# A recurrent scan on VectorE: another order of a step's nine operations, and other gaps for glue

### Which function is being tuned?

```python
def step(S, inp):
    logits_t, k_t, v_t, beta_t, q_t = inp
    ...
    kn = k_t / (jnp.linalg.norm(k_t, axis=-1, keepdims=True) + 1e-06)
    retrieved = jnp.einsum('bnij,bnj->bni', S, kn)
    delta = v_t - retrieved
    outer = delta[..., :, None] * kn[..., None, :]
    S_upd = jnp.tanh(beta_t[..., None] * S + outer)
    w = uw[..., None, None]
    S_new = (1.0 - w) * S + w * S_upd
    Sq = jnp.einsum('bnij,bj->bni', S_new, q_t)
    ...
```

### What does the change do?

On VectorE the step's nine operations get another order. With g the step, 0 and 1 the halves and (0), (1), (2) the gaps:

- before: product 0, sum with the decayed state 1 of step g-1, retrieve 0, (0), outer product 0, blend 1 of step g-1, (1), product 1, (2), retrieve 1, blend 0, outer product 1
- after: (0), product 0, blend 1 of step g-1, retrieve 0, product 1, outer product 0, retrieve 1, (1), outer product 1, (2), sum with the decayed state 1 of step g, blend 0

On ScalarE the two tanhs of a step follow each other, then the two keeps of the next step; its glue stands behind them. The lists of TensorE and GpSimd stay as they are.

```diff
@@ -968,20 +968,18 @@
             nc.scalar.activation(warm[:, :], halves[:, 0:1], ACT.Gelu)
             for k in TURNS:
                 for p in range(CH):
+                    if (k, p) == (0, 0):
+                        keep(0, 0, 0)
+                        keep(1, 0, 0)
+                    act_between(p, k)
                     if real(k):
                         v = k * CH + p + 1
-                        if v > 1:
-                            squash(1, v - 1)
-                        else:
-                            keep(0, 0, 0)
-                    act_between(p, k)
-                    if real(k):
                         squash(0, v)
-                        keep(1, k, p)
+                        squash(1, v)
                         if v < T:
                             keep(0, *divmod(v, CH))
+                            keep(1, *divmod(v, CH))
             a, b, c, d = LAST
-            squash(1, T)
             gelu1_last(b)
             x1_norm_last(c)
             copy_x1nT_last(c)
@@ -1396,27 +1394,25 @@
             for k in TURNS:
                 for p in range(CH):
                     g = k * CH + p
+                    dve_between(p, 0, k)
                     if real(k):
                         if p == 0:
                             dve.wait_ge(filled, k + 1)
                             dve.wait_ge(kn_banked, k + 1)
                         product(0, k, p)
                         if g:
-                            add_decayed(g - 1)
+                            blend(1, g - 1)
                         retrieve(0, k, p)
-                    dve_between(p, 0, k)
-                    if real(k):
+                        product(1, k, p)
                         outer_product(0, g)
-                        if g:
-                            blend(1, g - 1)
+                        retrieve(1, k, p)
                     dve_between(p, 1, k)
                     if real(k):
-                        product(1, k, p)
+                        outer_product(1, g)
                     dve_between(p, 2, k)
                     if real(k):
-                        retrieve(1, k, p)
+                        add_decayed(g)
                         blend(0, g)
-                        outer_product(1, g)
 
             def norm_row(n, src, ready, count, c):
                 norm_stats(n, 0, src, ready, count)
@@ -1429,7 +1425,6 @@
                     gate_product(m, 1, c)
 
             a, b, c, d = LAST
-            add_decayed(T - 1)
             blend(1, T - 1)
             norm_row(NORM_X1, x1[:, c % X1R], x1_ready, c + 1, c)
             sum_level(0, 0, N // 4, 0)
```

### What does the profiler show before the change?

One profiled execution on the slowest core, in us unless ns is written; L12 is line 12 of the kernel. 1 busy time (PEld: TensorE's weight loads), 2 busy tenths in 40 slices (PEclk: granted clock), 3 DMA queues, 4 the chain that ended last, 5 costly groups with the idle time before them and its releaser, 6 DMA issues.

```text
span 1248.9 us, 28622 instructions
## 1 busy us (share of the span) xinstructions
PE 960.5 (77%) x7090; PEld 840.2 (67%) x7090; DVE 1206.5 (97%) x6192; ACT 860.2 (69%) x2792; POOL 1004.8 (80%) x2107
## 2 busy tenths in 40 slices
PE   5777777777777777777777777787777777777887
PEld 4667666666666666666766666676666666666777
DVE  5999999999999999999999999999999999999992
ACT  4676677777777777777777777777777777776652
POOL 4799888888888888888888888888888888888772
PEclk9999999999999999999999999999999999999999
DMA  3411111111111101111101111101111111111000
GB/s 70 152 32 31 32 35 32 23 23 36 34 37 36 22 20 37 33 36 36 24 20 35 35 35 37 27 19 31 35 35 37 36 20 22 35 31 34 7 6 9
DMA packets 162005, 41.47 MB, mean 33 GB/s; under 512 B 134192, under 2 KB 151856, under 8 KB 161840
## 3 DMA queue, kind: packets, MB, share of 16 engines
q1 hardware_dynamic: 161568, 39.61, 14.4%
q10 hardware_dynamic: 272, 0.03, 0.0%
HBM read 28.46 MB, written 9.11 MB: 30 GB/s over the span
## 4 chain that ended last, share of the span: by engine, by line
DVE 89%; issue 8%; POOL 1%; PE 1%; DMA 1%; ACT 0%; SPq 0%; POOLq 0%; ACTq 0%
DVE S L1042 20%; DVE Pk L1011 20%; DVE delta L1017 17%; DVE PS L1025 10%; DVE PS L1033 8%; DVE cst L1106 3%; DVE gate_t L1123 2%; DVE shift L1114 1%; DVE cmv L1110 1%; DVE bo L1061 1%; DVE PS L1054 1%; DVE ss L1143 1%; DVE xpT L1133 1%; DVE usum_e L1223 1%; DVE sq_t L1088 0%
## 5 line engine op out<-in xcount | busy, mean ns | idle before, releaser
L510 POOL TENSOR_TENSOR bS<-S,vb_ring 128x96 f32<-128x96 f32 x1022 | 414.7, 406 | 191.7 <-DVE S L1042 189.6
L697 ACT ACTIVATE G<-S,r_ring 128x96 f32<-128x96 f32 (+1 forms) x1024 | 406.5, 397 | 74.1 <-DVE S L1042 10.4
L702 ACT ACTIVATE PS<-PS 128x96 f32<-128x96 f32 (+1 forms) x1024 | 267.8, 262 | 267.8 <-DVE PS L1033 133.1
L1469 PE MATMUL PS<-bS,ident 128*128 128x96 f32 x1024 | 236.2, 312 | 237.9 <-DVE PS L1025 234.7
L501 POOL TENSOR_TENSOR Pq<-S,q_ring 128x256 f32<-128x256 f32 x512 | 376.8, 736 | 0.7 <-DVE S L1042 0.7
L1469 PEld LDWEIGHTS PS<-bS,ident 128*128 128x128 f32 x1024 | 152.3, 188 | 332.3 <-DVE PS L1025 330.7
L1042 DVE SCALAR_TENSOR_TENSOR S<-PS,r_ring,G 128x96 f32<-128x96 f32 (+1 forms) x1024 | 349.6, 341 | 1.0 <-ACT PS L702 1.0
L1025 DVE TENSOR_TENSOR PS<-delta,PS 128x96 f32<-128x96 f32 (+1 forms) x1024 | 293.5, 287 | 1.1
L1480 PE MATMUL PS<-Pq,ident 128*128 128x128 f32 x1984 | 269.6, 279 | 30.6 <-POOL Pq L501 30.6
L1011 DVE TENSOR_TENSOR Pk<-S,PS 128x96 f32<-128x96 f32 (+1 forms) x1024 | 286.8, 280 | 4.9 <-POOL Pk L491 3.1
L1017 DVE TENSOR_REDUCE delta<-Pk 128x3 f32<-128x99 f32 (+1 forms) x1024 | 287.7, 281 | 1.3
(11 more groups left out here) (136 smaller groups left out, 1188.2 us busy)
## 6 DMA issues: line engine op xcount, KB each, us to landing
q_ring<-q_scratch SPq DMA_DIRECT2D x32, 256.0 KB
kn_ring<-kn_scratch SPq DMA_DIRECT2D x32, 256.0 KB, 2.9
vb_scratch<-vb_st SPq DMA_DIRECT2D x31, 128.0 KB, 4.9
vb_ring<-vb_scratch SPq DMA_DIRECT2D x31, 128.0 KB, 2.1
bo_own<-bo SPq DMA_DIRECT2D x248, 8.0 KB, 1.8
x_in<-x_dram SPq DMA_DIRECT2D x32, 64.0 KB
kn_scratch<-kn_st SPq DMA_DIRECT2D x126, 16.0 KB
out_dram<-o_st SPq DMA_DIRECT2D x31, 64.0 KB
```

Source lines behind the costliest of these rows:

```text
L510: nc.gpsimd.tensor_tensor(bS[:, HALF[h]], S[:, (g - 1) % SR, HALF[h]], vb_ring[:, c % 2, 1, HALF[h], s].unsqueeze(2).to_broadcast([P, ROWS ...
L697: nc.scalar.activation(G[:, HALF[h]], S[:, (g - 1) % SR, HALF[h]], ACT.Copy, scale=r_ring[:, c % 2, 1, s:s + 1]).then_inc(G_ready[h], 1)
L702: nc.scalar.activation(U[h], pre[h], ACT.Tanh).then_inc(U_ready[h], 1)
L1469: nc.tensor.matmul(PS[:, A, 0:ROWS[0] * N], ident[:, :], bS[:, HALF[0]].rearrange("p i j -> p (i j)"), start=False, stop=True, skip_group_ ...
```

### How long did it take before?

| | before |
|---|---|
| time, median of 3 runs | 1252.46 us (1251.0 to 1253.49) |
| profiled execution: time, span | 1250.66 us, 1248.9 us |
| VectorE (DVE) busy | 1206.5 us, 97% of the span |
| GpSimd (POOL) busy | 1004.8 us, 80% |
| TensorE (PE) busy | 960.5 us, 77% |
| ScalarE (ACT) busy | 860.2 us, 69% |
| chain that ended last | DVE 89%, issue 8%, the rest 1% each or less |

### Faster or slower?

The kernel now needs 5.5% more time.

The changed kernel takes 1320.7 us (median, 1320.2 to 1320.93) against 1252.53 us before: a ratio of 1.055, 95% interval 1.0538 to 1.0562, 68 us slower. It lies above the forecast range (1265 to 1298 us).

What follows compares the result with a forecast made beforehand. VectorE, busy 97% of the span, was taken to bound the kernel; with the bare step kept, waits of 12.0 + 17.3 = 29.3 us on top of 1252.53 us gave 1282 us, 8 times in 10 between 1265 and 1298 us.

Steps and rivals of the forecast that it cites:

- The bare step: VectorE's step between outer products of half 0: three dependent pairs in either order, so within 0.02 us of 2.32 us.
- Statistics of two norms in the moved gap 0: Two glue operations there read fresh TensorE results; VectorE waits 0.40 and 0.64 us, in 30 and 27 turns: 29.3 us.
- the start of half 0's blend: On VectorE, estimated from spacings at about 1.13 us after outer product 0, just as its tanh is ready.
- The signal from TensorE: Time for TensorE's signal to reach the waiting VectorE, taken as 0.06 us within the waits of 0.40 and 0.64 us.
- What counts is gap 0.: Gap 0 moves from behind retrieve 0 to ahead of product 0; its glue comes at 1.36 instead of about 2.2 us.

### Why was the prediction wrong?

The direction was right, the size was less than half: a slowdown of 29 us was forecast, 68 us were measured. **The main cause of the slowdown is that small glue operations of gap 1 (slot 1 of a step) now run beside GpSimd's S\*q (line 501: uscale, `over` and lgap of the router) or its decayed state of half 1 (line 510: the router's first count and lexp) and are held until that operation ends.** With all of them but lexp moved to other gaps, the kernel took 1294.09 us instead of 1320.7; with the statistics of two norms moved as well, 1264.86 us; with these statistics moved and the small operations left, 1310.37 us. So the held operations are worth 27 us while the statistics wait and 45.5 us once they don't; about 7 us of the latter is what TensorE's lower clock took from the kernel with the statistics alone moved (0.24 us a turn at two steps).

- *The bare step keeps its 2.32 us, since three dependent pairs are left in either order.* This held. Steps without contended glue take 2.32 to 2.36 us after, and with both causes removed a turn takes 37.49 us against 37.15 us before, 0.02 us a step.
- *Statistics of two norms in the moved gap 0 wait 0.40 and 0.64 us for TensorE, 29.3 us in all.* Mechanism and size held, but only where nothing hides these waits. With the stretched operations moved away, the statistics start 0.61 us (projection) and 0.83 us (down projection) after the start of the blend of half 0, where an operation that waits for nothing starts 0.22 us after it: 0.39 us in 31 turns and 0.61 us in 27, 28.6 us. Moving the statistics of that kernel too took off 29.2 us, of which the two steps with the waits make about 25 us by the step lengths. In the changed kernel itself the second wait costs only 0.27 us, because the stretched `over` of the same step comes ahead of it, and taking the two waits away alone gave 10 us. The forecast put the start of half 0's blend 1.13 us after the outer product of half 0 (its four terms add up to 1.14); it measured 1.12 us (687.99 to 689.11). The signal from TensorE, put at 0.06 us, measured 0.04 us (689.68, the end of the projection, to 689.72).
- *"What counts is gap 0."* This is the step that failed: it put the cost of gap 1 at nothing. The forecast took the glue in the gaps at the durations of the kernel before and looked only at the gap whose place among VectorE's operations moves most. Gap 1 keeps its distance from the outer product of half 0 (0.46 us before, 0.40 us after), but blend 1 now stands ahead of that outer product, and blend 1 is what lets GpSimd start. Before, none of these operations ran beside S\*q, and uscale ran while GpSimd waited for blend 1; after, they start inside S\*q, 0.74 us long, or inside the decayed state, 0.46 us long. uscale went from 0.146 to 0.666 us, `over` and lgap from 0.16 to 0.55 us, the first count from 0.17 to 0.44 us. Steps 3, 12 and 13 of each turn grew by 0.45, 0.27 and 0.33 us, and step 10 by 0.60 us with the wait behind it. That it is the form and not the place is shown by one edit: uscale written as a tensor_scalar with its second factor as the scalar took 0.20 us instead of 0.67 us, beside the same S\*q, and the step went back to 2.32 us.

The Trainium skill, page "SBUF — State Buffer", section "Who interferes with whom", says that a VectorE instruction with two SBUF inputs contends with a GpSimd instruction that reads SBUF, that tensor_scalar can in a two-port mode, that tensor_reduce never does on this chip, and that the second to issue fully blocks until the first has finished. The trace agrees on each. In 26 turns read, `over` (two SBUF tensors) and lgap (tensor_scalar on four elements) end within 0.04 us of the end of S\*q, uscale (two SBUF tensors) does so in 25 of them, and the first count (tensor_scalar on 16 elements) ends within 0.04 us of the end of the decayed state; lmax, a reduction, keeps 0.14 us where it was moved beside S\*q.

A smaller third cost, also not foreseen, is TensorE's clock. Its mean fell from 0.999 to 0.989, and in a few turns a step at the lower clock took 0.2 to 0.7 us more (step 11 2.57 us at 0.54). With uscale rewritten alone the lower clock took back nearly half of a gain: 0.45 us at step 3 in 31 turns, 13.9 us, became 7.6 us of time; four steps of that kernel, which ran at the lower clock in some turns, grew by 0.19 us a turn, about 6 us.

### What carries over to other kernels?

Moving an operation on one engine moves what it releases on the others: before a reordering, lay the neighbour's timeline under the gap where each small operation will run, not only under the operation that it waits for. Where VectorE and GpSimd both work all the time, sort VectorE's small operations by form, and keep those with two SBUF tensors, and tensor_scalars over several elements, out of GpSimd's long ones. An operation that lengthens without any wait in front of it shows as more busy time at the same count: compare the mean durations of the groups before looking at waits.

### What did the runs show of the hardware?

- Of the tensor_scalars that start inside an operation of GpSimd, lgap on 4 elements took 0.55 us (inside S\*q), the first count on 16 elements 0.44 us and lexp on 4 elements 0.25 us (inside the decayed state), while usum_e, on one element, kept its 0.20 us inside the decayed state; the rewritten uscale, also on one element, took 0.20 us, starting 0.08 us into S\*q.
- S\*q itself does not get longer by it: it has a mean of 736 ns before and 735 ns after.
- TensorE's granted clock fell to the lower level in some turns and not in others of the same kernel, at the same steps (with uscale rewritten, 0.57 over step 1 of one turn and 1.00 in the next). Step 0, ahead of such a fall at steps 1 and 2, keeps TensorE busy for 1.40 of 2.32 us, and follows VectorE's wait in step 15. Why one turn falls and the next doesn't was not settled.
